# Two weight blocks loaded earlier, the alibi table built in other tiles, and the adapters' A turned by VectorE in place of TensorE

## The diff under test

K's block 0 is loaded in the stage before Q, and VectorE clips tile 0 of Q and of K before it turns block 0 of the next weight. Each block of O's weight is loaded one pair of tiles earlier, block 0 ahead of V's first loads of q and k. The alibi table's first three parts are built in Q's last three tiles, and its two masks in K's tiles 0 and 13. A comes by 32x32 squares in eight loads a tile (two before), VectorE turns it in one instruction, and TensorE's transposes and ScalarE's copy go. Cut to its core:

```diff
# loads (SyncE)
+                if i == STEPS - NT:
+                    load_w(K, 0)
...
                 for s, n in enumerate(adapters):
-                    sp.dma_start(la_raw[s * RANK:(s + 1) * RANK, :],
-                                 lora_a[bass.ds(n, 1), :, :].rearrange("a r i -> (a r) i")).then_inc(la_loaded[s], 16)
+                    squares = lora_a[bass.ds(n, 1), :, :].rearrange("a r (k b j) -> b (a r) k j", b=NB, j=SQ)
+                    for b in range(NB):
+                        sp.dma_start(la_sq[b * SQ + s * RANK:b * SQ + (s + 1) * RANK, :, :], squares[b, :, :, :]).then_inc(la_loaded[s], 16)
...
                 if p == V:
                     if isinstance(t, int) and t == 0:
+                        load_w(O, 0)
...
+                if t == GT - 3:
+                    load_lora_a(0)
                 if t == GT - 2:
                     spread_bias()
-                    load_lora_a(0)
...
             def prep(p, b):
-                load_w(p + 1, b)
+                if p == V:
+                    if not (isinstance(b, int) and b >= KC - 1):
+                        load_w(O, b + 1)
+                elif not (p == Q and isinstance(b, int) and b == 0):
+                    load_w(p + 1, b)
# TensorE
-            def turn_a(t):
-                for k in range(KC):
-                    last = nc.tensor.transpose(xps[0][:, k * R2:(k + 1) * R2], la_raw[:, k * P:(k + 1) * P], ident[0:R2, 0:R2])
-                last.then_inc(la_turned, 1)
# ScalarE
-            def copy_a(t):
...
# VectorE
             def main(p, t, i, u):
-                if p == Q and isinstance(t, int) and t == 0:
-                    for w in range(2):
-                        dve.wait_ge(cT_ready[w], QUARTERS * PAIRS + 1)
-                if p in (Q, K) and isinstance(t, int) and t == 0:
-                    turn_w(p + 1, 0)
...
                         nc.vector.tensor_scalar(nat[:, u, c * 512:(c + 1) * 512], acc[c][:, :], CLIP, -CLIP, ALU.min, ALU.max).then_inc(acc_free[c], 1)
+                    if p == Q and isinstance(t, int) and t == 0:
+                        for w in range(2):
+                            dve.wait_ge(cT_ready[w], QUARTERS * PAIRS + 1)
+                    if isinstance(t, int) and t == 0:
+                        turn_w(p + 1, 0)
...
             def before_last():
+                turn_a(0)
...
+            def turn_a(t):
+                for w in range(2):
+                    dve.wait_ge(la_loaded[w], 16 * NB * (t + 1))
+                if not (isinstance(t, int) and t == 0):
+                    dve.wait_ge(u_done, t)
+                nc.vector.transpose(la_T[:, :, :].rearrange("p k r -> p (k r)"), la_sq[:, :, :].rearrange("p k j -> p (k j)")).then_inc(la_ready, 1)
...
             def main_last(t, i, u):
                 gates(t)
+                if not (isinstance(t, int) and t == NT - 1):
+                    turn_a(t + 1)
# GpSimd
-                if p == Q and isinstance(t, int) and t == NT - 1:
-                    build_alibi(0)
-                if p == K and isinstance(t, int):
-                    if t >= NT - 2:
-                        pool.wait_ge(act_lo_ready[1 - u], uses(K, PAIRS - 1) + 1 if t == NT - 2 else uses(V, 0) + 1)
-                    build_alibi({0: 1, NT - 3: 2, NT - 2: 3, NT - 1: 4}[t])
+                if p == Q and isinstance(t, int) and t >= NT - 3:
+                    build_alibi(t - NT + 3)
+                if p == K and isinstance(t, int) and t in (0, NT - 3):
+                    pool.wait_ge(act_lo_ready[1 - u], uses(K, i + u) + 1)
+                    build_alibi({0: 3, NT - 3: 4}[t])
```

More of the change, by code:

```diff
@@ L179, in adaln_attention_ffn @@
         gl_st = sb("gl_st", [P, 2, FW], F32R)
-        la_raw = sb("la_raw", [R2, D])
+        la_sq = sb("la_sq", [P, KC, SQ])
         q_in, k_in = (aux[:, n, :].rearrange("p (k n) -> p k n", k=KC) for n in range(2))
@@ L226, in adaln_attention_ffn @@
         ident_r_ready, comb_hi, g_stored = (sem(n) for n in ("ident_r_ready", "comb_hi", "g_stored"))
-        la_turned, la_ready = (sem(n) for n in ("la_turned", "la_ready"))
+        la_ready = sem("la_ready")
         u_done, u_masked, u_step, u_ready = (sem(n) for n in ("u_done", "u_masked", "u_step", "u_ready"))
@@ L491, in load_lora_a @@
                 if not (isinstance(t, int) and t == 0):
-                    sp.wait_ge(la_turned, t)
+                    sp.wait_ge(la_ready, t)
                 for s, n in enumerate(adapters):
-                    sp.dma_start(la_raw[s * RANK:(s + 1) * RANK, :],
-                                 lora_a[bass.ds(n, 1), :, :].rearrange("a r i -> (a r) i")).then_inc(la_loaded[s], 16)
+                    squares = lora_a[bass.ds(n, 1), :, :].rearrange("a r (k b j) -> b (a r) k j", b=NB, j=SQ)
+                    for b in range(NB):
+                        sp.dma_start(la_sq[b * SQ + s * RANK:b * SQ + (s + 1) * RANK, :, :], squares[b, :, :, :]).then_inc(la_loaded[s], 16)
             def load_lora_rows(t, i, u):
@@ L775, in before_last @@
                 pe.wait_ge(act_loaded[0], acts_in(F, 0, 0))
+                pe.wait_ge(tr_ready[0], uses(O, PAIRS) + 1)
                 lora_u(0, 0)
@@ L862, in main_combine @@
                     last.then_inc(acc_done[c][u], 1)
-                    if t == GT - 1 and c == 0:
-                        lora_a_in(0)
-                        turn_a(0)
                     if t == GT - 1 and c == 1:
@@ L877, in main_last @@
                         pe.wait_ge(gl_loaded[u], 64 * (i + 1))
-                        if not (isinstance(t, int) and t == NT - 1):
-                            lora_a_in(t + 1)
                     last = nc.tensor.matmul(acc3[c][:, 0:FCH], u_st[:, :], gl_st[:, 1 - u, c * FCH:(c + 1) * FCH],
@@ L883, in main_last @@
                         last.then_inc(ag_done, 1)
-                        if not (isinstance(t, int) and t == NT - 1):
-                            turn_a(t + 1)
                     if c == 1:
@@ L1072, in main_combine @@
                     nc.scalar.activation(dst, acc3[c][:, 0:FCH], ACT.Copy).then_inc(comb_hi, 1)
-                    if t == GT - 1 and c == 0:
-                        copy_a(0)
             def before_last():
@@ L1083, in main_last @@
                     split_act(F, t + 1, i + u, 1 - u)
-                    copy_a(t + 1)
                 act.wait_ge(gate_step, 6 * t + 2)
```

## What the kernel has to compute

```python
c = einsum('bsi,boi->bso', x, weight[expert_ids])          # a weight of its own per sequence
q, k, v = split(clip(c @ w_qkv.T, -8, 8), 3)
q, k = layer_norm(q) * q_w + q_b, layer_norm(k) * k_w + k_b
scores = q @ k.T * 32**-0.5 + slopes * (key - query)       # 32 heads of 32: the alibi table
x1 = x + softmax(where(causal, scores, -inf)) @ v @ w_out.T
h = x1 @ w_base.T + b_base + (x1 @ A[lora_ids].T) @ B[lora_ids].T   # rank 16, an adapter per sequence
out = x1 + ffn(h)     # h @ w_ffn.T + b + a routed low-rank term: softmax gate, ranks 8 to 64
```

## The kernel as it stood

| What | Value |
|---|---|
| Median of 3 runs | 1682.18 us |
| The profiled execution, its time | 1680.87 us |
| The profiled execution, its span | 1679.1 us |
| TensorE (PE) busy | 1619.1 us, 96% |
| VectorE (DVE) busy | 1060.7 us, 63% |
| ScalarE (ACT) busy | 565.1 us, 34% |
| GpSimd (POOL) busy | 388.0 us, 23% |
| VectorE's longest wait for `w_raw` at Q's start | 16.7 us |

### Its profile

One profiled execution on the slowest core, in us unless ns is written; L12 is line 12 of the kernel. 1 busy time (PEld: TensorE's weight loads), 2 busy tenths in 40 slices (PEclk: granted clock), 3 DMA queues, 4 the chain that ended last, 5 costly groups with the idle time before them and its releaser, 6 DMA issues.

```text
span 1679.1 us, 34381 instructions
## 1 busy us (share of the span) xinstructions
PE 1619.1 (96%) x11930; PEld 1429.3 (85%) x11930; DVE 1060.7 (63%) x1810; ACT 565.1 (34%) x989; POOL 388.0 (23%) x266
## 2 busy tenths in 40 slices
PE   7999899998999999999999999999999999999998
PEld 6999799996777777777777777878889999999998
DVE  6878688884988898896777776733333332334332
ACT  5676577772111111113554544411111211111100
POOL 0020213132221331252333332412222221111110
PEclk9999899999999999999999999999999999999999
DMA  8886877663344444436566654465555546434351
GB/s 283 253 282 217 187 228 232 224 216 95 100 125 116 112 111 125 121 92 126 126 128 120 121 118 101 103 188 172 156 163 117 129 104 120 107 101 121 88 122 52
DMA packets 477699, 243.51 MB, mean 145 GB/s; under 512 B 397340, under 2 KB 413724, under 8 KB 477092
## 3 DMA queue, kind: packets, MB, share of 16 engines
q1 hardware_dynamic: 477604, 242.22, 54.9%
HBM read 178.95 MB, written 63.20 MB: 144 GB/s over the span
## 4 chain that ended last, share of the span: by engine, by line
PE 82%; SPq 7%; DMA 5%; DVE 3%; issue 2%; ACT 2%; POOL 0%; ACTq 0%; DVEq 0%
PE acc L822 49%; PE acc L680 13%; PE wps L822 7%; SPq L383 3%; PE xps L659 2%; PE xps L919 2%; PE xps L752 2%; PE xps L807 2%; DMA x_in<-in_x 2%; DMA w_raw<-in_L_attn_w_out 1%; PE xps L796 1%; DMA cT_d<-cT_sb 1%; SPq L451 1%; PE wps L659 1%; SPq L377 1%
## 5 line engine op out<-in xcount | busy, mean ns | idle before, releaser
L822 PE MATMUL acc<-w_hi,act_hi 128*128 128x512 f32 (+1 forms) x1280 | 498.8, 390 | 14.0 <-DVE nat L1290 9.3
L822 PE MATMUL acc<-w_lo,act_hi 128*128 128x512 f32 (+1 forms) x1280 | 490.2, 383 | 0.0
L822 PE MATMUL acc<-w_hi,act_lo 128*128 128x512 f32 (+1 forms) x1280 | 490.2, 383 | 0.0
L1471 POOL TENSOR_TENSOR act_lo<-act_raw,act_hi 128x1024 fp32r<-128x1024 f32 x91 | 230.2, 2530 | 725.4 <-ACT act_hi L1010 725.4
L680 PE MATMUL acc<-wc,x_st 128*128 x2048 | 308.1, 297 | 1.7 <-DVE wc L1151 1.1
L822 PEld LDWEIGHTS acc<-w_hi,act_hi 128*128 128x128 f32 x1280 | 241.8, 189 | 69.9 <-DVE nat L1290 11.9
L822 PEld LDWEIGHTS acc<-w_hi,act_lo 128*128 128x128 f32 x1280 | 241.6, 189 | 46.4
L822 PEld LDWEIGHTS acc<-w_lo,act_hi 128*128 128x128 f32 x1280 | 242.2, 189 | 44.0
L680 PEld LDWEIGHTS acc<-wc,x_st 128*128 128x128 f32 x2048 | 268.6, 190 | 8.1 <-issue 4.1
L1465 POOL TENSOR_TENSOR c_sum<-c_sum,c_part 128x256 f32<-128x256 f32 x64 | 66.7, 1043 | 317.4 <-DVE c_sum L1180 317.4
L1010 ACT ACTIVATE act_hi<-act_raw 128x1024 fp32r<-128x1024 f32 x92 | 97.0, 1054 | 114.3 <-PE wps L896 67.0
(11 more groups left out here) (153 smaller groups left out, 2374.4 us busy)
## 6 DMA issues: line engine op xcount, KB each, us to landing
wc_raw<-in_L_cond_weight SPq DMA_DIRECT2D x128, 256.0 KB, 4.4
x_tr<-xT_d SPq DMA_DIRECT2D x96, 256.0 KB, 3.5
act_raw<-cT_d SPq DMA_DIRECT2D x48, 512.0 KB, 4.2
gl_st<-g_d SPq DMA_DIRECT2D x64, 136.5 KB, 2.7
x_in<-in_x SPq DMA_DIRECT2D x32, 256.0 KB, 4.5
xT_d<-x_tr SPq DMA_DIRECT2D x32, 256.0 KB, 4.2
cT_d<-cT_sb SPq DMA_DIRECT2D x64, 128.0 KB, 3.7
w_raw<-in_L_attn_w_qkv SPq DMA_DIRECT2D x64, 128.0 KB
```

What stands on the lines that cost most here:

```text
L822: last = nc.tensor.matmul(dst, a[:, u, k, :], w[:, k, cols], start=(k == 0 and n == 0), stop=(close and k == KC - 1 and n == 2))
L1471: nc.gpsimd.tensor_tensor(act_lo[:, u, :, :], act_raw[:, u, :, :], act_hi[:, u, :, :].bitcast(F32), ALU.subtract).then_inc(act_lo_ready[u], 1)
```

## Measured

Change in run time: -2.3%.

The kernel takes 1644.01 us, the median of 4 runs (1641.29 to 1645.83), against 1682.95 us (1679.61 to 1684.38): a ratio of 0.977, 95% interval 0.9748 to 0.9793, or 35 to 42 us less. The forecast was 1653 us, range 1643 to 1664. The profiled execution took 1645.83 us, 35.0 us less than that of before.

What follows compares the result with a forecast made beforehand. The prediction took TensorE to bound the kernel wherever the change acts, busy 96% of the span. Its terms, 12 us in V, 8 at the starts of Q and K and 9 in F, summed to 29 us: 1653 us, range 1643 to 1664.

Steps and rivals of the forecast that it cites:

- The first step: Wherever the change acts: TensorE, busy 96% of the span, gives back each removed wait or instruction nearly in full.
- The second step: V: TensorE's 13.4 us of waits for output weight blocks go, plus about 2.5 us lost at low clock; counted 12 us.
- The third step: Starts of Q and K: waits and 2.4 us of slow clock go, about 2 us returns for tile 1's clip; 8 us.
- The fourth step: F and its entry: 10.8 us of A's transposes go, about 2 us of wait before A's first product; counted 9 us.
- The feared turn: F: turned A comes late, TensorE waits 2.1 us in each of 16 tiles, 34 us, giving 1687 us; slower 0.03.
- The sum: Whole kernel: 12 + 8 + 9 = 29 us faster, so 1653 us.
- The fast end of the range: Whole kernel: 1643 us if all waits went and the clock stayed up.

## Afterwards

### Why the forecast was right, and where its terms were off

**The main cause.** In V, TensorE no longer waits for the blocks of the output weight. That stage went from 334.6 to 314.9 us, 19.7 of the 35.0 us between the two profiled executions. Before, the loads of a block stood in SyncE's queue behind eight loads of q and k, whose issues take 8.3 us, and TensorE wanted the block at the end of the same tile; now it wants it a pair of tiles later. With those loads moved ahead and nothing else changed, the stage took 315.9 us, so they do nearly all of it alone. The second cause is F: with the adapters' A turned by VectorE, F went from 261.8 to 249.8 us, and with that part alone it took 249.7 us. The starts of Q and K gave 3.3 us in the trace. Alone, the three parts were 16.6, 11.9 and 5.5 us faster by their ratios, 34 us in all, and together 35 to 42 us: within the intervals they add up. They do meet in V: the third part alone (K's first block loaded early, tile 0 clipped first, the alibi table spread) lets the loads at V's start be issued earlier and V was 5.6 us shorter with it, the output weight's loads alone gave 18.7 us there, and the whole change 19.7.

**The first step: a wait or an instruction of TensorE that goes comes off the end nearly in full.** Right. Of V's waits for the output weight, 13.4 us in seven pieces, all are gone and only 0.63 us came back, as a wait of the first scores for k; V's idle time fell by 12.7 us. VectorE and ScalarE were not next in line: their busy time in V is the same, 239 and 161 us, in a shorter stage.

**The second step: V counted as 12 us.** Mis-sized; it was 19.7. The forecast saw one fall of the clock behind the waits, 2.5 us, and took more than that off again for a wait passing on to the scores. There were two falls. Three further rows of the trace before (columns: stretch, its length; busy time of TensorE, its weight loads, VectorE, ScalarE, GpSimd; granted clock; DMA share; GB/s) show the rest of the first, at 780 us, and the second, around the 3.41 us wait for the last block:

```profile
780.00:785.00 5.00, 5.00 (x19) 3.99 (x18) 4.79 (x10) 1.76 (x3) 1.05 (x1) 0.82 0.94 148
1030.00:1035.00 5.00, 3.03 (x25) 2.59 (x26) 1.08 (x2) 1.20 (x2) 0.00 (x0) 0.60 0.27 41
1035.00:1040.00 5.00, 4.93 (x99) 4.03 (x102) 0.30 (x1) 1.73 (x4) 0.00 (x0) 0.72 0.00 0
```

With 775 to 780 us at 0.50, these four stretches miss about 2.5 + 0.9 + 1.5 + 1.4 = 6.3 us of work at the full clock (in the third TensorE was busy for 3.03 us only, at half clock); V's busy time fell by 7.0. That the falls come from the idling was tested: with TensorE kept busy by dummy transposes in the first and the last of the waits, and no load moved, both places ran at 1.00, the kernel was 5.4 us faster (2.4 to 8.4), and the mean granted clock of its 12 runs was 0.993 to 0.996, for 0.987 to 0.994 in 25 runs of the kernel before. The Trainium skill, "TensorE: Matmul & The Clock Gate", Part 1, says that the gate sets the clock by how busy the engine has been of late; that test agrees.

**The third step: the starts of Q and K counted as 8 us.** Mis-sized the other way; 3.3 in the profiled execution. The 6.15 us wait at Q's start went, and the wait of about 2 us that was foreseen in its place came (2.33 us). Two terms failed. K's waits for VectorE's clip, 3.1 us, were to go, with 1 us back at the masks, and 2.8 us stayed; the longest now, for the clip of K's tile 1, grew from 1.22 to 1.97 us. And a slower clock behind the waits that come was put at nothing: with 0.95 and 0.71 in Q and 0.88 and 0.78 in K, over 5 us each, it cost about 0.3 + 1.4 + 0.6 + 1.1 = 3.4 us. The first mask of the alibi table now runs beside the layer norm of Q's last tile, which VectorE works on while TensorE is at K's tile 0, so VectorE comes late to K's clips. The rows after are the mask, that layer norm, and the layer norm of K's tile 0, without a mask (GpSimd splits an activation beside both):

```profile
580.11 2.91 POOL L1481 TENSOR_SCALAR_AFFINE_SELECT alibi<-alibi 64x2048 f32<-64x2048 f32 x1
...
578.36 5.74 DVE L1288 TENSOR_TENSOR tr_sb<-tr_sb,ln_cols 128x1024 f32<-128x1024 f32 x2
...
590.67 4.38 DVE L1288 TENSOR_TENSOR tr_sb<-tr_sb,ln_cols 128x1024 f32<-128x1024 f32 x2
```

The mask costs VectorE 1.36 us there, and the turn of block 0, 1.3 us, still stands ahead of tile 1's clip as it did before. At K's end, where the masks stood before, TensorE had waited 1.9 us; now it waits 0.7 us there behind the second mask. The cost was moved, not hidden. Idle time in Q and K fell by 4.1 us, for 3.3 us of time. With only this part of the change, the same waits of 2.33 and 1.99 us came without a fall, and Q and K together took 367.9 us, 6.3 less than before; so in Q and K the part gave 3.3 us in one execution and 6.3 in another, by what the clock did.

**The fourth step: F and its entry counted as 9 us.** Nearly right; 12.0 - 0.8 = 11.2. The 128 transposes were put down at their busy time of 10.8 us, and the wait at F's entry, foreseen as about 2 us, is 1.6 us, once. In F itself 120 of the transposes went, 10.1 us by that rate, and 12.0 us came off; the 1.9 us more were not isolated. VectorE's transpose takes 445 ns a tile and nothing waits for it but the first:

```profile
L1364 DVE STREAM_TRANSPOSE la_T<-la_sq x16: 435/445/448, 1390.1 to 1617.7; 128x256 f32<-128x256 f32 x16
```

**The feared turn**, A late in each tile of F at 2.1 us a tile, did not come: the eight small loads land after a median 2.0 us, and are issued a tile ahead.

**The sum.** Of the 35.0 us between the profiled executions, V gave 7.7 more than its term, F and its entry 2.2 more, the starts 4.7 less, and stages that the sum left out 0.8 more. So the forecast of 29 us was 6 us short, and errors of opposite sign partly cancelled: had the starts given their 8 us, the time would have been about 1639 us by these numbers, outside the range. That it lies inside is in part luck. The fast end of the range, 1643 us, had been put down to all waits going and the clock staying up; the time came near it in another way, for waits of about 2 us stand in Q and K with a fall of the clock behind each, and V held more than was counted.

**What stays open.** O's stage was 2.0 us shorter, partly since a 2.17 us wait there for a split activation was 1.82 us this time and no fall of the clock followed. Nothing in the change aims at it, and in the kernels with one part of the change or with the dummy transposes that wait was 1.6 to 3.5 us, so it varies by itself. The stage ahead of Q was 1.5 us longer with K's block loaded in it, and 3.5 us longer with that part alone, against 384.2 to 386.1 us in four kernels without it; whether the load costs that was not tried.

### What to carry to other kernels

A short wait of the engine that bounds the kernel is priced with the slower clock behind it: read the granted clock in the stretches behind every wait of that kind, not only the first. A load that stands at the end of a queue of issues is best moved by one whole round, so that its place in the queue no longer matters; a single buffer is enough if its reader is done by then. When work of a second engine is moved out of a busy tile, the tile that it is moved into has to be read as closely as the one that it leaves.

### What the runs showed of the hardware

TensorE's clock has two levels, 1.2 and 2.4 GHz: in Q, the same matmuls of the kernel before start 0.23 us apart ahead of the 6.15 us wait and 0.43 us apart behind it, where the granted clock is 0.52. A wait of the same length, at the same place, need not bring the fall: behind 2.33 us in Q it came in the profile of the whole change (0.71 for 5 us) and not in that of the third part alone (no 5 us stretch of Q under 0.97). The Trainium skill, "TensorE: Matmul & The Clock Gate", Part 1, says that the count of slow matmuls at a kernel's start varies between runs of one kernel; these two rows are of a wait further in, in two kernels, and do not test that.

The kernel before spread from 1674.39 to 1687.62 us over 25 runs, and its granted clock goes with the time: the five runs with a mean clock under 0.990 took 1684.09 us or more, the six at 0.993 or over 1678.37 us or less. Behind which waits the clock fell in each of them was not seen. And 42 useless matmuls in two waits made the kernel 5.4 us faster.
